# Rounding FP4 weights on TensorE, with written orders for the start, in a Macaron block on eight cores

## The edit

Gate and up are cut into pieces of 4, 4 and 3 row tiles, and a piece is worked in parts of at most 512 columns, one PSUM bank each. For these parts and for one of the two down pieces, TensorE adds and subtracts the magic with two bf16 matmuls onto the normalized values in PSUM, and DVE multiplies by the scales; where ACT's second pass made the least step, DVE does it for most parts. The other down piece is normalized, rounded and scaled on GpSimd. The first h's codes and scaling go from GpSimd to DVE. Each engine has a written order of its own for everything up to the first down product, and TensorE's filler transposes there are gone. The first piece and the first two x tiles come in DMAs of their own.

```diff
-            PIECES = 3
+            PIECES = 4
...
-        turned = [banks[n] for n in (1, 2, 7, 1, 2, 1, 7, 2, 5, 7, 2, 7)]
+        turned = [banks[n] for n in (1, 2, 1, 2, 5, 7, 5, 7, 6, 7)]
...
+            (_, first), (_, second) = parts(0)
+            load_part(sp, 0, first, 0)
+            load_x_tile(sp, 0)
+            load_part(sp, 0, second, J)
+            for j in range(1, GU):
+                load_part(sp, j, slice(0, widths[j]), j)
+            load_x_tile(sp, 1)
+            for j in range(GU, J):
+                load_part(sp, j, slice(0, F), j)
+            for q in range(1, TILES // 2):
                 load_x(sp, q)
...
+        GROUPS = [(0, (0,)), (0, (1,)), (1, (0, 1)), (2, (0, 1)), (GU, (0,)), (GU + 1, (0, 1))]
+        RAW = [(j, n) for j, ns in GROUPS for n in ns]
+        BY_PE = [of for of in RAW if of[0] != GU]
+        CURVED = [(0, 0), (0, 1), (GU, 0)]
...
-        def codes_dve(dve, j):
-            dve.wait_ge(w_abs_ready, j + 1)
-            dve.tensor_tensor(w[j][:, :], w_magic[j % 3][:, 0:widths[j]], y_w[j], ALU.add).then_inc(w_codes_ready, 1)
-
-        def quantize_act(act, j):
-
-            act.wait_ge(w_chains[j % 2], j // 2 * 4 + 4)
-            curve(act, y_w[j], w_magic[j % 3][:, 0:widths[j]]).then_inc(w_abs_ready, 1)
...
+        def magnitude_act(act, j, n=0):
+            act.wait_ge(*normal_count(j, n))
+            if j >= GU:
+                act.wait_ge(w_codes_ready, SEEDS + 2 * (j - GU + 1))
+            if j == GU:
+                y = w[j][:, :]
+            else:
+                cols = parts(j)[n][1]
+                y = y_w[j][n][:, 0:cols.stop - cols.start]
+            (curve if (j, n) in CURVED else magnitude)(act, y, magic_of(j, n)).then_inc(w_raw_ready, 1)
+
+        def magic_ready(j, n):
+            return (w_raw_ready, raw_count(j, n)) if (j, n) in CURVED else (w_abs_ready, FLOORED.index((j, n)) + 1)
+
+        def floor_dve(dve, j, n=0):
+            dve.wait_ge(w_raw_ready, raw_count(j, n))
+            at_least_one_step(dve, magic_of(j, n)).then_inc(w_abs_ready, 1)
+
+        CODE_STEPS = 4
 
         def codes_pool(pool, j):
-
-            pool.wait_ge(w_codes_ready, j + 1)
+            ch = Chain(pool, w_code_ready, j - GU, CODE_STEPS)
+            y, magic = w[j][:, :], magic_of(j, 0)
+            g = GROUPS.index((j, (0,)))
+            pool.wait_ge(w_chains[g % 2], group_start(g) + 3)
+            ch.step(pool.tensor_tensor(blocks(y, FP4_BLOCK), blocks(y, FP4_BLOCK), spread(w_inv[j % 2][:, 0:NBH], FP4_BLOCK),
+                                       ALU.mult))
+            pool.wait_ge(*magic_ready(j, 0))
+            ch.done(pool.tensor_tensor(y, magic, y, ALU.add))
+            ch.done(pool.tensor_tensor(y, magic, y, ALU.subtract))
+            pool.wait_ge(w_turned_ready, 2 * (j - 1))
+            pool.memset(wq[j % 2][:, F:HW], 0.0)
+            ch.step(pool.tensor_tensor(blocks(wq[j % 2][:, 0:F], FP4_BLOCK), blocks(y, FP4_BLOCK),
+                                       spread(w_scale[j][:, 0:NBH], FP4_BLOCK), ALU.mult))
+            ch.close()
...
+        SEEDS = 4
+
+        def seed_banks_pe(pe):
+
+            for n in (0, 1):
+                for bank in y_w[n]:
+                    turn(pe, bank, [ident[:, :]] * (BANK // P)).then_inc(w_codes_ready, 1)
+
+        def round_pe(pe, j, n):
+
+            cols = parts(j)[n][1]
+            pe.wait_ge(*magic_ready(j, n))
+            to, magic = y_w[j][n][:, 0:cols.stop - cols.start], magic_of(j, n)
+            pe.matmul(to, ident_b[:, :], magic, start=False, stop=False, skip_group_check=True)
+            pe.matmul(to, minus_ident_b[:, :], magic, start=False, stop=True, skip_group_check=True).then_inc(w_codes_ready, 1)
+
+        def scale_codes_dve(dve, j, n):
             if j >= 2:
...
-            if jobs[j] is None:
-                pool.memset(wq[j % 2][:, n:WIDTH], 0.0)
-            pool.tensor_tensor(wq[j % 2][:, 0:n], w_magic[j % 3][:, 0:n], w[j][:, :], ALU.subtract)\
-                .then_inc(w_code_ready, 1)
-            pool.wait_ge(w_code_ready, j + 1)
-            pool.tensor_tensor(blocks(wq[j % 2][:, 0:n], FP4_BLOCK), blocks(wq[j % 2][:, 0:n], FP4_BLOCK),
-                               spread(w_scale[j % 3][:, 0:n // FP4_BLOCK], FP4_BLOCK), ALU.mult).then_inc(w_row_ready, 1)
...
+                dve.wait_ge(w_turned_ready, 2 * (j - 1))
+            if j == GU + 1 and n == 0:
+                dve.memset(wq[j % 2][:, F:HW], 0.0)
+            cols = parts(j)[n][1]
+            dve.wait_ge(w_codes_ready, SEEDS + codes_count(j, n))
+            dve.tensor_tensor(blocks(wq[j % 2][:, cols], FP4_BLOCK), blocks(y_w[j][n][:, 0:cols.stop - cols.start], FP4_BLOCK),
+                              spread(w_scale[j][:, of_blocks(cols)], FP4_BLOCK), ALU.mult).then_inc(w_row_ready, 1)
...
+        def first_h_codes_dve(dve):
+            dve.wait_ge(hcodes_ready, 1)
+            dve.tensor_tensor(hq[:, 0, 0:F], h_magic[:, 0], h[:, 0], ALU.subtract).then_inc(hcode_ready, 1)
+            dve.wait_ge(hcode_ready, 1)
+            dve.tensor_tensor(blocks(hq[:, 0, 0:F], FP4_BLOCK), blocks(hq[:, 0, 0:F], FP4_BLOCK),
+                              spread(scale[:, 0, 0:NBH], FP4_BLOCK), ALU.mult).then_inc(hq_ready, 1)
...
+        def first_down_pe(pe):
+            pe.wait_ge(hlo_ready, 1)
+            turn(pe, hT_ps, [hq[:, 0, tile(t)] for t in range(HA, KF)]).then_inc(hT_ready, 1)
+            pe.wait_ge(xlo_ready, turned_x[0])
+            given[0] = 1
+            down_pe(pe, down_ps, (hT_hi, hT_lo), 0, HA // 2, 1)
+            pe.wait_ge(hhi_ready, 2)
+            subtract(pe, hT_ps[:, 0:HW - BANK], hT_hi[:, HA:KF, :]).then_inc(hrest_ready, 1)
+            down_pe(pe, down_ps, (hT_hi, hT_lo), HA // 2, HA, 1)
+            down_pe(pe, down_ps, (hT_hi, hT_lo), HA, KF, 2).then_inc(down_ready, 1)
...
+        def start_dve(dve):
...
+            normal_x_dve(dve, 2)
+            scale_codes_dve(dve, GU + 1, 0)
+            sum_x_dve(dve, 2)
+            scale_codes_dve(dve, GU + 1, 1)
+            first_h_dve(dve)
+            normal_x_dve(dve, 3)
+            sum_x_dve(dve, 3)
+            sum_first_h_dve(dve)
+            first_h_codes_dve(dve)
...
+        def start_act(act):
...
+            magnitude_x_act(act, 4)
+            high_first_h_act(act)
+            second_h_magnitude_act(act)
+            low_first_h_act(act)
+            low_x_act(act, 3)
+            high_rest_first_h_act(act)
+            gate_silu_act(act, 2, True)
+            low_rest_first_h_act(act)
...
+        def start_pe(pe):
...
+            gate_up(pe, 2, 0, x_lows=3)
+            rest_weights_pe(pe, GU + 1, 8)
+            pe.wait_ge(hcodes_ready, 1)
+            gate_up(pe, 2, BANK)
+            turn_x_pe(pe, 3)
+            rest_weights_pe(pe, GU + 1, 9)
+            gate_up(pe, 2, 2 * BANK).then_inc(gu_ready, 1)
+            first_turn_h_pe(pe)
+            rest_x_pe(pe, 3)
+            first_rest_h_pe(pe)
...
+        PLAN = [("start",), ("exponent",)]
+        PLAN += [("first_ffn", 2), ("high", 0), ("high", 1), ("high", 2)]
...
-                        elif what == "first_gate_up":
-                            first_gate_up_pe(pe, *n)
+                        if what == "start":
+                            start_pe(pe)
+                        elif what == "first_ffn" and n == [2]:
+                            pass
...
```

More of the change, by code:

```diff
@@ L352, in magnitude, with square, raised @@
             return act.activation(magic, y, ACT.Abs, scale=MAGIC)
-        curves = iter(range(J + CURVED_X))
+        squares = [0]
+        def square(act, y, magic):
+            act.activation(magic, y, ACT.Square, scale=CURVE).then_inc(squared, 1)
+            squares[0] += 1
+            return squares[0]
+        def raised(act, magic, count):
+            act.wait_ge(squared, count)
+            return act.activation(magic, magic, ACT.Identity, bias=least_step[:, 0:1])
         def curve(act, y, magic):
-            act.activation(magic, y, ACT.Square, scale=CURVE).then_inc(squared, 1)
-            act.wait_ge(squared, next(curves) + 1)
-            return act.activation(magic, magic, ACT.Identity, bias=least_step[:, 0:1])
+            return raised(act, magic, square(act, y, magic))
         def x_steps(i):
@@ L402, in filled @@
             if len(half.shape) == 3:
-                return bank_of(u)[:, 0:PIECES * P].rearrange("p (t n) -> p t n", n=P)
+                return bank_of(u)[:, 0:DOWN_TILES * P].rearrange("p (t n) -> p t n", n=P)
             return bank_of(u)[:, 0:half.shape[1]]
         def load_x(eng, q):
-            eng.dma_start(X[:, 2 * q:2 * q + 2, :].rearrange("p i d -> p (i d)"), x[q, :, :]).then_inc(x_in[q], 16)
-        def load_quantized(sp):
[L410 to L417, removed]
-                load_x(sp, q)
@@ new lines, in load_x_tile, with x_landed, parts, of_blocks @@
+        def load_x_tile(eng, i):
+            eng.dma_start(X[:, i, :], x[0, :, i * D:(i + 1) * D]).then_inc(x_in[i], 16)
```

(260 more changed lines are left out.)

306 lines of the change are left out of this document (191 added, 115 removed).

## The program it belongs to

```python
def fp4_quant_dequant(x):                 # blocks of 16 along the last axis
    scale = jnp.maximum(jnp.max(jnp.abs(xb), axis=-1, keepdims=True) / 6.0, 1e-12)
    idx = jnp.searchsorted(_MID, jnp.abs(xb / scale))
    return (_GRID[idx] * jnp.sign(xb / scale) * scale).reshape(shape)
...
gate = fp4_linear(x, w_gate)              # 256 -> 704, both sides quantized
y = fp4_linear(x, w_up)
h = jax.nn.silu(gate) * y
return fp4_linear(h, w_down)              # 704 -> 256
...
x = x + 0.5 * _L0_ffn_ref(_layernorm(x), w_gate, w_up, w_down)
```

## The kernel as it stood

| | us |
|---|---|
| median of 3 runs | 240.14 (240.01 to 240.46) |
| profiled execution, its own time | 239.83 |
| its span, slowest core (all: 236.2 to 238.1) | 238.1 |
| TensorE busy | 206.2 (87%) |
| VectorE busy | 181.5 (76%) |
| ScalarE busy | 156.9 (66%) |
| GpSimd busy | 138.5 (58%) |

### Profiler output for the unedited kernel

How to read it: one execution, slowest core, us unless ns; L and a number is a source line. 1 busy time by engine, 2 the same in 40 slices (tenths; PEclk the granted TensorE clock), 3 DMA queues, 4 the chain that set the end, 5 groups by cost and what they waited for, 6 DMA issues and landing times.

```text
span 238.1 us, 3800 instructions; the slowest of 8 cores (236.2 to 238.1 us)
## 1 busy us (share of the span) xinstructions
PE 206.2 (87%) x1251; PEld 168.0 (71%) x1251; DVE 181.5 (76%) x403; ACT 156.9 (66%) x344; POOL 138.5 (58%) x207
## 2 busy tenths in 40 slices
PE   0059789989999998899998899999898998998975
PEld 0038677678888887777685446766698997877975
DVE  2899868978988777685988857677957367899871
ACT  2358768667787778779868678673473566645642
POOL 3189866965976864694797666954614121325640
PEclk9999979999999999999999999999999999999999
DMA  5999510000000000000000000000000000000001
GB/s 132 279 309 322 140 29 1 1 0 3 0 0 0 4 0 0 3 1 0 0 3 0 22 0 1 3 1 0 4 0 0 3 0 0 3 1 0 0 30 61
DMA packets 6611, 8.08 MB, mean 34 GB/s; under 512 B 2560, under 2 KB 4736, under 8 KB 6592
## 3 DMA queue, kind: packets, MB, share of 16 engines
q1 hardware_dynamic: 6592, 7.84, 11.5%
HBM read 7.19 MB, written 0.52 MB: 32 GB/s over the span
## 4 chain that ended last, share of the span: by engine, by line
PE 52%; DVE 16%; ACT 15%; POOL 8%; issue 6%; DMA 3%; SPq 0%; DVEq 0%; POOLq 0%
PE gu L317 4%; PE gu L318 4%; PE hT_ps L327 4%; PE gu L322 3%; DMA w<-in_gate_up 3%; PE hT_ps L1610 3%; PE xd L317 3%; PE xd L322 3%; PE xd L318 3%; POOL hq L600 2%; PE gu L1235 2%; PE gu L1600 2%; POOL hq L606 2%; PE gu L1236 2%; PE gu L1239 2%
## 5 line engine op out<-in xcount | busy, mean ns | idle before, releaser
L317 PE MATMUL gu<-gu_hi,f_xT_hi 128*128 128x512 f32 (+1 forms) x70 | 28.1, 402 | 0.2 <-DVE w L449 0.2
L318 PE MATMUL gu<-gu_lo,f_xT_hi 128*128 128x512 f32 (+1 forms) x70 | 26.7, 381 | 0.0
L600 POOL TENSOR_TENSOR hq<-h_magic,h_room 128x704 f32<-128x704 bf16 x11 | 17.0, 1546 | 12.3 <-DVE h_room L721 12.3
L322 PE MATMUL gu<-gu_hi,f_xT_lo 128*128 128x512 f32 (+1 forms) x72 | 21.4, 378 | 0.0
L606 POOL TENSOR_TENSOR hq<-hq,scale 128x704 f32<-128x704 f32 (+1 forms) x12 | 16.3, 1359 | 3.0 <-DVE hq L379 2.1
L327 PE MATMUL gu<-ident,wq 128*128 128x128 f32 x23 | 4.6, 330 | 15.4 <-POOL wq L467 14.8
L317 PE MATMUL xd<-dn_hi,hT_hi 128*128 128x256 f32 x60 | 16.3, 295 | 0.0
L588 POOL TENSOR_TENSOR xq<-xq,scale 128x256 f32<-128x256 f32 x12 | 8.1, 675 | 13.3 <-DVE xq L379 12.6
L318 PE MATMUL xd<-dn_lo,hT_hi 128*128 128x256 f32 x60 | 15.5, 281 | 0.0
L317 PEld LDWEIGHTS gu<-gu_hi,f_xT_hi 128*128 128x128 f32 x70 | 13.4, 191 | 2.2 <-DVE w L449 0.5
L318 PEld LDWEIGHTS gu<-gu_lo,f_xT_hi 128*128 128x128 f32 x70 | 13.5, 193 | 1.5
(11 more groups left out here) (367 smaller groups left out, 757.6 us busy)
## 6 DMA issues: line engine op xcount, KB each, us to landing
in_raw<-in_L_attn_in_proj_w SPq DMA_DIRECT2D x1, 1160.0 KB, 13.7
w<-in_gate_up SPq DMA_DIRECT2D x3, 384.0 KB, 7.0
X<-in_L_attn_x SPq DMA_DIRECT2D x4, 256.0 KB, 10.0
fc_raw<-in_L_attn_fc_w SPq DMA_DIRECT2D x1, 1024.0 KB, 16.9
pj_raw<-in_L_attn_proj_w SPq DMA_DIRECT2D x1, 1024.0 KB, 18.0
w<-in_L_ffn_w_down SPq DMA_DIRECT2D x2, 352.0 KB, 10.3
out_raw<-in_L_attn_out_proj_w SPq DMA_DIRECT2D x1, 512.0 KB, 14.7
out_x<-X SPq DMA_DIRECT2D x4, 128.0 KB, 1.7
```

The source lines that it names most:

```text
L317: pe.matmul(out, w_hi, m_hi, start=start, stop=False, skip_group_check=shared)
L318: return pe.matmul(out, w_hi, m_lo, start=False, stop=False, skip_group_check=shared)
L322: return pe.matmul(out, w_lo, m_hi, start=False, stop=stop, skip_group_check=shared)
L600: pool.tensor_tensor(hq[:, odd, cols], h_magic[:, odd, cols], h[:, odd, cols], ALU.subtract)\
```

## Measured

About level: a run takes 0.24% more time than it did.

| | before | after |
|---|---|---|
| median, 19 runs each | 239.80 us | 240.32 us |
| ratio after / before | | 1.0024 (95% interval 1.0012 to 1.0035) |
| profiled execution, its own time | 239.83 | 240.41 |
| its span, slowest core | 238.1 (core 1) | 238.6 (core 3) |
| TensorE / VectorE / ScalarE / GpSimd busy | 206.2 / 181.5 / 156.9 / 138.5 | 209.6 / 184.6 / 153.3 / 125.8 |

What follows compares the result with a forecast made beforehand. DVE was taken as fullest up to the first down product (9.44 us of 10), TensorE as the limit behind it. 2.7 us won less 1.6 given back left about 1.1: 239.1 us, 8 times in 10 between 237.2 and 241.2.

Steps and rivals of the forecast that it cites:

- VectorE's list up to the first h: Start of the kernel: DVE's list added up from 3.6 us, with about 2 us idle, first h ready near 44.5 us.
- the working by columns: Up to the first down product: DVE's passes lost and gained, at the old rates, give it 1.3 us more in all.
- 2.7 us sooner than 48.24: First h's turn on TensorE: at about 45.5 us instead of 48.24, a gain of 2.7 us.
- From the first to the second h's turn 9.6 us, where it took 8.0: Between the two turns: ACT's list waits for DVE work behind the first h's scaling, giving back 1.6 us.
- the way named for the other side: DVE's list stalls on TensorE and ACT values, TensorE at lower clock: 3 us more idle, 242.0 us; slower 0.25.
- What is won at the second h's turn stays won: Behind the second h's turn: TensorE is the limit, 19.66 us of 20, so the gain there is kept.

## Review

### Why the prediction was wrong

The main cause of the slowdown is one part of the change: the first h's codes and scaling, two passes, on VectorE. It makes that h ready for TensorE to turn (transpose) a little sooner, but everything behind it on VectorE 1.9 us later; TensorE then waits for it by way of ACT's list, and its clock falls in the wait. With that part alone put back on GpSimd, the changed kernel takes 238.07 us, 0.9905 of before (0.9890 to 0.9921), against 1.0024 with it; added alone to the kernel before, it takes 241.32 us, 1.0054 (1.0036 to 1.0073). The rest of the change gains about 2.3 us (0.95% of 239.8), and in its company the part costs about 2.9 (1.0024 less 0.9905 is 1.19%; the bare medians, 240.32 and 238.07 us, lie 2.3 apart). The forecast was 239.1 us, 1.1 us faster; measured were 240.32 us, 0.24% slower.

- **VectorE's list up to the first h.** The forecast added up VectorE's rows with 2 us of idle and had the first h scaled at 44.5 us and turned at 45.5. Measured: 44.0 and 45.35. The sum held to 0.5 us, but not all of its terms. VectorE's busy time up to that point rose by 3.1 us (34.5 on the profiled core of before, up to the first h's sum, and 37.6 on that of after), where the working by columns gave 1.3; about 1.0 of the rest is one tiny instruction held up beside a GpSimd pass (last section). The smaller first loads started VectorE 0.35 us sooner by the medians of the eight cores (3.96 against 4.31 us), where 0.7 was taken.

- **The first h's turn "2.7 us sooner than 48.24."** Between the slowest cores this held: 48.24 us before, 45.35 after, 2.9 us. It holds for few cores, though. 48.24 us is the latest of the eight, and TensorE's clock had fallen on that core just before (0.83 between 30 and 40 us). The eight turned the first h between 46.33 and 48.24 us, median 46.97; after, they do between 44.94 and 45.35, median 45.17. By the medians the gain is 1.8 us.

- **"From the first to the second h's turn 9.6 us, where it took 8.0."** This is the step that failed. It saw that ACT's list keeps the first h's copies around VectorE's work on the fifth x and the second h, and gave 1.6 us for that, but no term of the sum was for TensorE's clock behind the wait; the lower clock stood only in the way named for the other side. Measured: 7.8 us before and 10.0 to 11.2 after, 11.2 on the slowest core. So the slowest core won 2.9 us at the first turn and lost 3.3 from there to the second, where 2.7 and 1.6 were forecast. TensorE waited 2.4 us for the high copy and 0.7 for the low one, and then ran from 50.0 to 54.4 us at a granted clock of 0.50:

```profile
48.49 0.76 PE L336 MATMUL hT_ps<-hT_hi,minus_ident 128*128 128x512 f32 x1 [2.37 <-ACT hT_hi L1998]
49.94 0.69 PE L326 MATMUL hT_ps<-ident,hq 128*128 128x128 f32 x2 [0.69 <-ACT hT_lo L2002]
50.28 0.56 PE L316 MATMUL xd<-dn_hi,hT_hi 128*128 128x256 f32 x1
50.64 0.42 PE L317 MATMUL xd<-dn_lo,hT_hi 128*128 128x256 f32 x1
50.85 0.41 PE L316 MATMUL xd<-dn_hi,hT_hi 128*128 128x256 f32 x1
```

  These are rows of TensorE's timeline in the changed kernel; starts 0.21 us apart are the 1.2 GHz level. With filler transposes in the wait and nothing else changed, the clock stayed at 1.00 on all cores, the starts were 0.12 us apart, and the distance was 8.6 us; the kernel took 0.9935 of before (0.9910 to 0.9959). With the codes back on GpSimd it was 6.9 us wherever the clock stayed up. So, of the 10.0 to 11.2 us, 1.7 (8.6 less 6.9) are VectorE's delay and 1.4 to 2.6 the lower clock. Had the clock stayed up, the forecast of 9.6 would have been 1.0 us too long; as it was, it came up to 1.6 too short. The Trainium skill, in "TensorE: Matmul & The Clock Gate", section "HAM oscillation — how this bites in real kernels", describes a kernel whose bursts of matmuls are parted by waits for DMA longer than these, and in which each next burst starts at the lower clock. The trace agrees in kind: here waits of 2.4 and 0.7 us, for another engine, were enough for it on all eight cores.

- **What is won at the second h's turn stays won.** In both kernels this held to 0.4 us: from that turn to the end it took 181.9 to 182.3 us on every core of their profiled executions. It is why a start of 57 us decides the time of 240. It is not sure for every core of every execution: with the fillers two cores, and with the codes back on GpSimd one core, had their clock fall between 90 and 100 us and took 183.6 to 183.7 us.

- **The way named for the other side** was that VectorE's list would stall on values coming back from TensorE and ACT, at a lower TensorE clock. VectorE did not: its waits between 10 and 44 us fell from 3.3 to 0.7 us. The lower clock did come, but on TensorE's own path, behind a wait of its own; only then, between 45 and 57 us, did VectorE wait longer than before (2.2 against 1.3 us, 1.0 of it for the slow down product). The fillers that the change took out were not needed for the fall: with all of them in place and only the codes moved to VectorE, the clock fell on five of eight cores. These are VectorE's waits from 10 to 44 us, of before and then of after:

```profile
DVE w L449 <- ACT w_magic L360: 3.1, 3, 2.1
DVE f_xn L703 <- ACT x_magic L360: 0.2, 1, 0.2
```

```profile
DVE x_magic L377 <- ACT x_magic L351: 0.7, 2, 0.5
```

The sum was also rounded by 0.1: 240.14 less 1.1 is 239.0, and 239.1 with 3 us more is 242.1. Nothing hangs on that.

ACT's order is only half the matter. With its copies of the first h put ahead of the two magnitudes, TensorE's first wait fell to 0.57 us, yet it then waited 1.37 us for a residual that VectorE had queued behind the third h and 0.60 us for the second h, the second turn came only 1.2 us sooner by the medians, and the kernel took 1.0003 of before (0.9988 to 1.0018). Not settled is how the gain of the rest divides between rounding on TensorE, the smaller first loads and the written orders: no run took them apart.

### What to carry to other kernels

Moving a pass to a faster engine makes that value early and everything behind it on the engine late: before counting the gain, list what the engine does next and who waits for it. Here the passes on GpSimd took 1 us longer and let TensorE turn the first h only 0.3 us later, as it was busy until then anyway, while 1.9 us on VectorE delayed the second h. Where a change opens a wait on TensorE, price the matmuls behind it at the lower clock too: here the clock fell on all eight cores behind waits of 2.4 and 0.7 us, on five behind 2.0 us, and on two behind 0.56 and 0.69. Read such a place on all cores, not only on the slowest.

### What the runs showed of the hardware

- The lower clock does not come on every core that waits. With about the same wait, five cores showed it and three did not in the kernel before with the codes on VectorE alone; with the codes on GpSimd, where the waits were 0.56 and 0.69 us, two of eight did, and lost 1.4 us (8.3 against 6.9). Between 90 and 98 us TensorE waits twice 0.69 us on every core of all six kernels profiled here, and in that stretch the clock fell on 3 of these 48 cores, at a cost of some 1.5 us each. What decides between the cores stays open.

- A tiny VectorE instruction can last until GpSimd's pass beside it ends. In the changed kernel a multiplication on 16 columns took 1.14 us (1.14 to 1.15 on all eight cores), where the same instruction took 0.11 a few microseconds later; it ended with GpSimd's pass (31.31 plus 1.39 is 32.70), and stood with 1.06 us on the chain of waits that leads to the first h. Rows of the timeline:

```profile
31.31 1.39 POOL L552 TENSOR_TENSOR wq<-w,w_scale 128x704 f32<-128x704 f32 x1
...
31.58 1.14 DVE L344 TENSOR_SCALAR scale<-amax 128x16 f32<-128x16 f32 x1
...
39.07 0.11 DVE L344 TENSOR_SCALAR scale<-amax 128x16 f32<-128x16 f32 x1
```

  The Trainium skill, "SBUF — State Buffer", section "SBUF: two separate sides", says that VectorE and GpSimd share a pair of ports by an exclusive lock, which a VectorE operation needs in a two-port mode or with two inputs in SBUF, and that the one that comes second waits until the other's instruction is over. These rows agree in time; no run here shows the mode of that multiplication or tested the lock by itself.
